# Moving the ReLU and the neighbour product from the node rows to the edge rows of a graph network kernel

## The edit

The normalised rows are written by VectorE straight into h1s, without ReLU, and that is what h_table holds. The transpose of the node side reads h1s. The expansion swaps its operands (the windows are the stationary side, the one-hots the moving side), so that its result is transposed, channels by edges; ScalarE evicts it with ReLU into ehT, TensorE multiplies it with W_neigh, and VectorE adds bneigh into row_out, which GpSimd scatters. The store of h_table, the loads of keys and windows, the expansion and the scatter come two steps earlier in a quad's life, LAG is 16, and the neighbour product is that of quad s-15 in place of s-11.

```diff
-LAG = 18
+LAG = 16
...
-        nxn = comb1[:, 0, :, :]
+        ehT = comb1[:, 0, :, :].rearrange("p t c -> p (t c)")
...
                     def store_h1(j, par):
-                        sp.wait_ge(n_hn, j + 1)
+                        sp.wait_ge(n_norm, j + 1)
...
-                        if there(s - 15):
-                            load_keys(s - 15, odd)
-                        if there(s - 16):
-                            load_hidden(s - 16, even)
+                        if there(s - 13):
+                            load_keys(s - 13, odd)
+                        if there(s - 14):
+                            load_hidden(s - 14, even)
                         if there(s - 3):
                             store_msg(s - 3, odd)
-                        if there(s - 13):
-                            store_h1(s - 13, odd)
+                        if there(s - 11):
+                            store_h1(s - 11, odd)
...
                     def scatter(q, par):
-                        pool.wait_ge(x_rows, q + 1)
+                        pool.wait_ge(n_hn, q + 1)
...
-                        if there(s - 18):
-                            scatter(s - 18, even)
+                        if there(s - 16):
+                            scatter(s - 16, even)
...
-                        wait_used(dve, n_turned, j, 1)
+                        wait_used(dve, n_turned, j, 2)
+                        if not at_first(j, 2):
+                            dve.wait_ge(h1_stored[par], half_count(j, par, 16) - 16)
                         for t in range(QT):
-                            last = nc.vector.tensor_scalar(nxn[:, t, :], x1[:, par, t, :], nmv[:, t, 0:1], nrstd[:, t:t + 1], ALU.subtract, ALU.mult)
+                            last = nc.vector.tensor_scalar(h1s[:, par, t, :], x1[:, par, t, :], nmv[:, t, 0:1], nrstd[:, t:t + 1], ALU.subtract, ALU.mult)
...
-                    def hidden_out(j, par):
-                        dve.wait_ge(n_neigh, j + 1)
-                        if not at_first(j, 2):
-                            dve.wait_ge(h1_stored[par], half_count(j, par, 16) - 16)
-                        nc.vector.tensor_tensor(h1s[:, par, :, :], neigh_ps[:].rearrange("p (t c) -> p t c", t=QT),
+                    def hidden_out(q, par):
+                        dve.wait_ge(n_neigh, q + 1)
+                        if not at_first(q, 2):
+                            dve.wait_ge(scattered[par], half_count(q, par, 64) - 64)
+                        nc.vector.tensor_tensor(row_out[:, par, :, 0:C], neigh_ps[:].rearrange("p (t c) -> p t c", t=QT),
                                                 bneigh[:].unsqueeze(1).broadcast_to([P, QT, C]), ALU.add).then_inc(n_hn, 1)
...
-                        if there(s - 17):
-                            edge_hots(s - 17, odd)
-                        if there(s - 12):
-                            hidden_out(s - 12, even)
+                        if there(s - 15):
+                            edge_hots(s - 15, odd)
+                        if there(s - 16):
+                            hidden_out(s - 16, even)
...
+                        if there(s - 16):
+                            evacuate(s - 16, by_half(ehT), tiles_ps(rows_at), x_sum, n_neigh, x_rows, ACT.Relu)
                         if there(s - 9):
                             clamp(s - 9, nu_ps[:], bm1_top, nclamp[:], n_u, n_clamp)
-                        if there(s - 18):
-                            rows_out(s - 18, even)
                         if there(s - 11):
-                            evacuate(s - 11, nhT[:], turn_ps[:], n_turned, n_neigh, n_hT, ACT.Relu)
+                            evacuate(s - 11, nhT[:], turn_ps[:], n_turned, n_self, n_hT, ACT.Relu)
...
-                                    last = nc.tensor.matmul(tile_ps(rows_at, 2 * g + h), hotT[half_of(h), par, g, w, :], hwin[half_of(h), par, g, w, :],
+                                    last = nc.tensor.matmul(tile_ps(rows_at, 2 * g + h), hwin[half_of(h), par, g, w, :], hotT[half_of(h), par, g, w, :],
...
-                        if there(s - 17):
+                        if there(s - 15):
                             if there(s - 8):
                                 pe.wait_ge(n_aggT, s - 8 + 1)
-                            edge_rows(s - 17, odd)
+                            edge_rows(s - 15, odd)
...
-                        if there(s - 11):
-                            pe.wait_ge(n_y, s - 11 + 1)
+                        if there(s - 15):
+                            if there(s - 11):
+                                pe.wait_ge(n_y, s - 11 + 1)
                             if there(s - 9):
                                 pe.wait_ge(n_x1, s - 9 + 1)
-                            product(s - 11, neigh_ps, nhT, wneigh, None, n_hT, n_hn, n_neigh)
+                            product(s - 15, neigh_ps, ehT, wneigh, None, x_rows, n_hn, n_neigh)
...
-                            turn(nxn, n_turned)
+                            turn(h1s[:, even, :, :], n_turned)
...
                         if there(s - 10):
-                            wait_used(pe, n_hn, s - 10, 1)
-                            if at_first(s - 10, 1):
+                            if there(s - 15):
+                                pe.wait_ge(n_hn, s - 15 + 1)
+                            elif there(s - 9):
                                 pe.wait_ge(n_x1, s - 9 + 1)
```

More of the change, by code:

```diff
@@ L969, in step @@
                             node_out(s - 11, odd, late)
-                        if there(s - 17):
-                            row_keys(s - 17, odd)
+                        if there(s - 15):
+                            row_keys(s - 15, odd)
                         if there(s - 1):
@@ L1052, in evacuate @@
                         nc.scalar.activation(out, ps, func).then_inc(done, 1)
[L1054 to L1059, removed]
                     nc.scalar.preload_act_table_set("natural_log_exp_and_others")
@@ L1153, in step @@
                         if there(s - 8):
-                            if there(s - 18):
-                                pe.wait_ge(x_rows, s - 18 + 1)
+                            if there(s - 16):
+                                pe.wait_ge(x_rows, s - 16 + 1)
                             block_sums(s - 8, even)
```

## The computation

```python
edge_index = jnp.stack([src, dst])
h = relu(layernorm(x))
x = x + L0(h, edge_weight, ..., src, dst)    # messages gathered by src, summed by dst, then an MLP
h = relu(layernorm(x))
# second layer: row = src, col = dst
out = h @ W_self.T + b_self
neigh = h[col] @ W_neigh.T + b_neigh         # one row for each edge
agg = segment_sum(neigh, row)
count = clip(segment_sum(ones, row), 1, None)
x = x + out + agg / count
```

## Where the time went without the edit

| | us |
|---|---|
| median of three runs | 1727.57 |
| span of the profiled execution | 1730.2 |
| PE busy in it | 1550.4 (90%) |
| DVE / ACT / POOL busy | 1414.7 / 1137.0 / 1085.9 |
| PE busy in 420-600, 600-800, 800-1000, 1000-1200 us | 177.61, 196.45, 195.79, 199.85 |
| PE busy in 1380-1420, 1420-1440 us | 22.73, 2.25 |
| last scatter of the pipeline issued | 1429.53 |
| first load of the second loop | 1439.9 |

### One profiled run, no edit

How to read it: one execution, slowest core, us unless ns; L and a number is a source line. 1 busy time by engine, 2 the same in 40 slices (tenths; PEclk the granted TensorE clock), 3 DMA queues, 4 the chain that set the end, 5 groups by cost and what they waited for, 6 DMA issues and landing times. The chain is left out here.

```text
span 1730.2 us, 52569 instructions
## 1 busy us (share of the span) xinstructions
PE 1550.4 (90%) x14618; PEld 1214.4 (70%) x14618; DVE 1414.7 (82%) x4723; ACT 1137.0 (66%) x2695; POOL 1085.9 (63%) x943
## 2 busy tenths in 40 slices
PE   3688689999999999999999999999999845998996
PEld 1344457777777777777777777777777744888886
DVE  8998468988888898888898888888988724788886
ACT  6957677877877777777777777777774311344443
POOL 6930543477666666666676677776763463677776
PEclk9889689999999999999999999999999967999999
DMA  3000255777777777777777776777766545899997
GB/s 94 0 1 9 72 138 156 201 219 225 211 227 214 220 225 212 223 217 220 224 216 224 216 205 198 206 202 199 210 188 191 146 142 163 250 281 272 272 280 210
DMA packets 281446, 327.75 MB, mean 189 GB/s; under 512 B 42556, under 2 KB 208958, under 8 KB 281348
## 3 DMA queue, kind: packets, MB, share of 16 engines
q1 hardware_dynamic: 204356, 248.84, 49.6%
q0 software_dynamic: 25248, 52.08, 10.9%
q10 hardware_dynamic: 51744, 25.70, 5.2%
HBM read 206.74 MB, written 119.72 MB: 189 GB/s over the span
## 5 line engine op out<-in xcount | busy, mean ns | idle before, releaser
L803 POOL DMA_INDIRECT xg<-in_x,srcs x392 | 414.3, 1057 | 354.9 <-issue 238.1
L814 POOL DMA_INDIRECT row_table<-row_out,posq x392 | 387.7, 989 | 169.2 <-issue 114.7
L1304 PE MATMUL psum<-bin_rows,bin_hot 64*128 64x129 f32 x3920 | 249.9, 281 | 47.7 <-DVE bin_hot L1276 46.6
L1304 PEld LDWEIGHTS psum<-bin_rows,bin_hot 64*128 64x128 f32 x3920 | 232.2, 192 | 65.5 <-DVE bin_hot L1276 50.9
L1146 PE MATMUL psum<-hwin,hotT 64*128 64x128 f32 x2352 | 165.3, 289 | 16.4 <-DMA hwin<-h_table 13.5
L1146 PEld LDWEIGHTS psum<-hwin,hotT 64*128 64x128 f32 x2352 | 147.1, 196 | 29.7 <-issue 17.5
L1046 ACT ACTIVATE xn<-xg,shift,rstd 128x128 f32<-128x128 f32 x392 | 161.0, 493 | 0.8 <-DVE shift L868 0.6
L1134 PE MATMUL psum<-hot,win 64*128 64x128 f32 x2352 | 159.2, 282 | 1.2 <-DVE hot L898 1.2
L1276 DVE TENSOR_TENSOR bin_hot<-iota,bin_rel 128x1280 f32<-128x1280 f32 x98 | 148.3, 1514 | 4.3
L1134 PEld LDWEIGHTS psum<-hot,win 64*128 64x128 f32 x2352 | 140.3, 189 | 13.4 <-DVE hot L898 1.5
L1112 PEld LDWEIGHTS psum<-wneigh,nhT 128*128 128x128 f32 x784 | 96.1, 192 | 70.3 <-issue 70.0
(11 more groups left out here) (167 smaller groups left out, 3572.8 us busy)
## 6 DMA issues: line engine op xcount, KB each, us to landing
win<-msg_table SPq DMA_DIRECT2D x392, 96.8 KB
hwin<-h_table SPq DMA_DIRECT2D x392, 96.0 KB
bin_rows<-row_table SPq DMA_DIRECT2D x196, 162.5 KB, 3.6
msg_table<-msgw SPq DMA_DIRECT2D x98, 258.0 KB
nx<-in_x_nodes SPq DMA_DIRECT2D x98, 256.0 KB
h_table<-h1s SPq DMA_DIRECT2D x98, 256.0 KB
y_table<-ys SPq DMA_DIRECT2D x61, 256.0 KB
out<-xg ACTq DMA_DIRECT2D x50, 256.0 KB, 4.1
```

What stands on the lines that cost most here:

```text
L803: nc.gpsimd.indirect_dma_start(out=xg[:, par, t, :], out_offset=None, in_=ins["x"], in_offset=bass.IndirectOffsetOnAxis(ap=srcs[:, par, t: ...
L814: nc.gpsimd.indirect_dma_start(out=row_dram, out_offset=bass.IndirectOffsetOnAxis(ap=posq[:, par, t:t + 1], axis=0), in_=row_out[:, par, t ...
L1304: last = nc.tensor.matmul(bank[2 * slot + b][:, h * MW:(h + 1) * MW], bin_hot[half_at(b), slot % 2, w, h * P:(h + 1) * P], bin_rows[half_a ...
```

## On the chip

The kernel needs nearly the same time, 0.47% less.

The changed kernel takes 1720.43 us (median of 8 runs, 1716.76 to 1722.66); the kernel before, timed with it, takes 1727.65 us. The medians are 7.2 us apart; the ratio is 0.9953, with a 95% interval of 0.994 to 0.9965, which is 6 to 10 us faster. Both times are inside the predicted range and behind its centre by 5 to 7 us.

A forecast was written before the change was run, and what follows sets the result against it. The prediction took TensorE to bound the steady part (busy 769.7 of 780 us). From 1727.6 us it took 7 for the relieved wait and 8 net for the shorter drain: 1712.6, so 1713 us, range 1703 to 1724.

The forecast's parts named there:

- The first term of the sum: Steady part: VectorE's bneigh addition no longer waits for the h_table store, nor TensorE's bias row behind it; 7 us gained.
- the second term: Drain: two pipeline steps fewer at 6.17 us each, 12.3 us, less perhaps 4 us for added neighbour products; net 8 us.
- The 6.17 us: Length of one drain step in the kernel before, said to be set by hwin load, eviction and scatters.
- The 4 us for the products: Drain: four steps gain a neighbour product of 1.16 to 1.74 us, perhaps 4 us together on the path.
- The risk that was named: Expansion, eviction, product, addition chained within a step: eviction 0.3 us late in 98 steps costs 29 us, giving 1742; slower 0.06.

## Looking back

### Why the prediction was right in direction and range, and where it missed

**The sum.** It had 7 us from a relieved wait in the steady part and 8 us from a shorter drain, 1713 us in all. The change brought 7.2 us (6 to 10 by its interval), and 9.4 us when it was timed again. The direction holds, the size is about half to two thirds.

**The main cause of the measured gain is the freed buffer.** Before, VectorE's addition of the bias had to wait for the store of h_table to leave its buffer, and TensorE waited behind VectorE. With four buffers for those rows and nothing else changed, the kernel before took 1721.29 us, 6.1 us less (3 to 9 by the interval), and TensorE's wait behind the addition fell from 8.9 to 4.6 us. The changed kernel with its edge side put back by two steps, so that it frees the buffer and moves the product but keeps the old length of the pipeline, took 1721.91 us, 5.5 us less than the kernel before. The first term of the sum, 7 us, was about right in its price.

**The step that failed is the second term, 8 us for two steps fewer, because it looked at the drain alone.** Added to the freed buffer, the two steps brought 3.9 us (1717.98 us against 1721.91), or 1.5 us by the first timing of the changed kernel (1720.43). In the drain itself they are real: from the last quad's filter activation to the last scatter the changed kernel takes 121.9 and 122.1 us, and 130.5 and 130.8 us with the edge side put back, 8.6 us more. What the prediction entered at nothing is the time ahead of the drain. The last quad's filter activation starts at 1296.9 and 1295.3 us in the changed kernel, and at 1291.4 and 1289.9 us with the edge side put back, 5.5 us sooner. Of these, 4.7 us lie between quad 24 and quad 97 (869.4 and 868.9 us against 865.2 and 863.7). The last scatter is left only 3.2 us sooner. The kernel before with four buffers also reaches its last filter activation at 1291.5 us.

**Why the changed kernel's trace hides this.** Beside the kernel before, whose last filter activation starts at 1296.6 us and whose drain takes 132.9 us, all of the changed kernel's gain stands in the drain (10.9 us). The relief of the full steps and the loss by the two earlier steps nearly cancel there, and only the runs with one part of the change show both. No run has the two steps fewer without the freed buffer, so it is not shown whether the shift costs this time by itself or only undoes the relief.

**The terms of the drain.** The prediction had two steps of 6.17 us less 4 us for the neighbour products that the drain gains, 8.3 us; 10.9 were measured. The 6.17 us are one of the longer steps: the last eight of the kernel before take 5.8 us on average. The 4 us for the products did not show, though one of them took 2.07 us there where 1.16 to 1.74 were expected. The kernel with the edge side put back has them too, and its drain is 2.3 us shorter than that of the kernel before, not longer; it stores the normalised rows five steps ahead of the load of their windows, not three. With the store moved so that there are three again, the drain took 134.3 us in one trace, 1.4 us longer than in the kernel before and 12.3 us longer than in the changed one. So what two steps are worth in the drain, 8.6 or 12.3 us, depends on which of the two kernels is the comparison; each rests on one or two traces.

**By which mechanism the two earlier steps cost the time ahead of the drain is open.** The work of a step is the same in both forms. What grows is TensorE's wait behind VectorE's addition: 4.4 and 2.9 us between 420 and 1200 us with the edge side later, 6.3 and 6.0 in the changed kernel. VectorE in turn waits longer for the windows of messages, 28.6 and 29.6 us against 22.6 and 17.3. When two loads a step were issued by ScalarE in place of SyncE, both waits went, from 28.6 us to none and from 6.3 to 0.6, so they hang together; but the kernel before with four buffers waits 28.0 us for those windows and has only 4.6 us on TensorE. A shorter distance from the store of h_table to the load of its windows went with the longer steady part in one run (869.6 us), but that run's last filter activation came at 1291.0 us all the same, and the four-buffer kernel has the short distance and 865.9 us.

**The risk that was named did not occur.** The new chain of expansion, ReLU eviction, product and addition within one step could have cost 0.3 us a step. In the trace the eviction runs in the hole ahead of nclamp, which shrank from 0.90 to 0.33 us in the step shown, and the product starts 1.28 us after it ends. The kernel that has this chain and the old length of the pipeline is 5.5 us faster than the kernel before, so the chain costs nothing that can be seen.

**A wait and its releaser.** One such wait in the trace before: VectorE's addition started 3.67 us after the store's issue, and had been idle for the last 0.89 us; TensorE's bias row then came 1.25 us late.

```profile
704.61 0.39 SPq L722 DMA_DIRECT2D h_table<-h1s  x1
...
708.28 0.69 DVE L926 TENSOR_TENSOR h1s<-psum,bneigh 128x512 f32<-128x512 f32 x1 [0.89 <-DMA h_table<-h1s]
...
709.03 0.39 PE L1102 MATMUL psum<-bias,ones 3*128 3x512 bf16 x2 [1.25 <-DVE h1s L926]
```

For a DMA issued by GpSimd, the Trainium skill, DMA: Bandwidth & Descriptors, section Anatomy of one DMA — SWDGE (gpsimd) path, puts the fixed cost mostly on the receipt that the last byte has landed, about 2 us. This store is issued by SyncE. Here too the buffer comes free well after the 0.39 us of issue, but the 3.67 us hold more than a receipt, and no run here parts them.

### What to carry to other kernels

Price a shorter software pipeline over all of it. The drain steps that fall away are easy to read (here 8.6 us), but compare also when the last quad enters the drain, for the same shift can take time from the steps before it (here 5.5 us). Where in a trace a gain shows is not what brings it: here all of it showed in the drain, and more than half of it stayed when the shorter drain was taken back. When a wait is taken away and another grows by as much, look at the engine that bounds the stretch: with four buffers VectorE's waits summed to the same, TensorE's wait behind them fell from 8.9 to 4.6 us, and the kernel became 6.1 us faster. A relief that can be had alone is best tried alone first; the four buffers gave 6.1 us of a change that brought 7.2 to 9.4.

### What the runs showed of the hardware

- Two 0.48 us DMA issues a step, moved from SyncE to ScalarE, took away all waits of VectorE for the window loads (28.6 us between 420 and 1200 us) and gave TensorE 14.2 us of waits for ScalarE's eviction; the kernel became about 7 us slower (1724.85 us against 1717.98).
- Two traces of one kernel (the changed one with its edge side two steps later) stood 5.0 us apart at the filter activation of quad 16 (329.8 and 324.8 us) and level at quad 24 (426.2 and 426.2 us). This difference in the filling of the pipeline did not last, and a single trace says little of it.
- TensorE's granted clock was 1.00 of full speed (2.4 GHz) from 420 to 1200 us in both kernels. It was 0.70 on average from 1380 to 1420 us before and 0.79 after, 1.2 GHz being 0.50; the same 24 expansion matmuls took 1.61 us at full clock (kernel before, at 701.64 us) and 2.93 us in the drain of the same kernel (at 1398.09 us, granted clock 0.50), where TensorE had been idle 4.76 us ahead of them.
